# Last layer: gate and up products of seven of eight tiles from split operands in three passes, three banks emptied at once, integers made on GpSimd

### What is the reference?

```python
x = act_qdq(x)                                  # round(x / s) * s, s = max|x| / 32767, over the whole tensor
up = act_qdq(x @ lpbq_dequant(w_up).T)          # w_up, w_gate: 384 x 128, 4-bit integers times block scales
gate = act_qdq(x @ lpbq_dequant(w_gate).T)
sig = fixed_qdq_u16(jax.nn.sigmoid(gate))
gate = act_qdq(gate * sig)
o = act_qdq(gate * up)
return o @ lpbq_dequant(w_down).T
```

### Which lines change?

Tile 0 is computed as before, from f32 operands. For tiles 1 to 7 the integers `xq` and the weights are each split in two fp32r parts, high (a rounded copy) and low (what is left), and each product becomes three fp32r matmuls that add up in one bank: low weight by high x, high weight by low x, high by high. ScalarE makes the high parts, VectorE the low part of x, GpSimd the low part of the weights. Gate and up have a tensor of three banks each, which ScalarE empties with one 128x1536 instruction instead of three of 128x512. The integers of tiles 2 to 7, which VectorE made, are made by GpSimd, in place in `xT`. VectorE's loop has one subtraction and two maxima for each tile.

```diff
--- before.py
+++ after.py
@@ -2307,22 +2307,32 @@
...
-        up_first = sb("up_q", [P, W], I16)
+        up_first = wraw[:, 0:2, :].rearrange("p k c -> p (k c)").bitcast(I16)
...
-        PS = [ctx.enter_context(nc.psum_tensor(f"ps{c}_f3", [P, T4], F32)) for c in range(8)]
+        psGU = [ctx.enter_context(nc.psum_tensor(f"psGU{k}_f3", [P, NI, T4], F32)) for k in range(2)]
+        PS = [psGU[c // NI][:, c % NI, :] for c in range(2 * NI)]
+        PS += [ctx.enter_context(nc.psum_tensor(f"ps{c}_f3", [P, T4], F32))[:] for c in range(2 * NI, 8)]
+        xh, xl = sb("xh", [P, 2, T4], F32R), sb("xl", [P, 2, T4], F32R)
+        wh, wl = sb("wh", [P, 2, L3_I], F32R), sb("wl", [P, 2, L3_I], F32R)
...
         def xq(i):
-            return qb[:, i % 2, 0:T4]
+            return xT[:, i, :]
+
+        def xq_high(i):
+            return xh[:, i % 2, :]
+
+        def xq_low(i):
+            return xl[:, i % 2, :]
         NST = F3_STATS_STEPS - 1 + 5 * 3 + 3
...
@@ -2341,13 +2351,25 @@
                     pool.wait_ge(s("absmax").sem, s("absmax").at(n + 1))
                     nc.gpsimd.partition_all_reduce(gm[:, k:k + 1], amr[:, k:k + 1], P, bass.bass_isa.ReduceOp.max)\
                         .then_inc(s("gmax").sem, 1)
+                    if n:
+                        continue
+                    pool.wait_ge(s("w_high").sem, s("w_high").at(1))
+                    nc.gpsimd.tensor_tensor(wl[:], wT[:, 0:2, :], wh[:], ALU.subtract).then_inc(s("w_split").sem, 1)
+                    pool.wait_ge(s("scale_ready").sem, s("scale_ready").at(1))
+                    pool.wait_ge(s("quant").sem, s("quant").at(2))
+                    pool.wait_ge(s("xT_ready").sem, s("xT_ready").at(ITERS))
+                    for i in range(2, ITERS):
+                        nc.gpsimd.tensor_scalar(xq(i), xT[:, i, :], inv[:, X:X + 1], MAGIC, ALU.mult, ALU.add)\
+                            .then_inc(s("x_scaled").sem, 1)
+                        pool.wait_ge(s("x_scaled").sem, s("x_scaled").at(i + 1))
+                        nc.gpsimd.tensor_scalar(xq(i), xq(i), -MAGIC, None, ALU.add).then_inc(s("quant").sem, 1)
...
@@ -2367,12 +2389,24 @@
                 pe.wait_ge(s("v_ready").sem, s("v_ready").at(3))
                 pe.wait_ge(s("xT_ready").sem, s("xT_ready").at(ITERS))
                 for i in range(ITERS):
-                    pe.wait_ge(s("quant").sem, s("quant").at(i + 1))
-                    for n in range(NP):
-                        pe.wait_ge(s("hidden_b").sem, s("hidden_b").at(max(0, (i - 1) * NP + n + 1)))
-                        nc.tensor.matmul(PS[n][:], wT[:, n // NI, n % NI * P:(n % NI + 1) * P], xq(i),
-                                         start=True, stop=True).then_inc(s("hidden").sem, 1)
-                pe.wait_ge(s("hidden_b").sem, s("hidden_b").at(ITERS * NP))
+                    if i:
+                        pe.wait_ge(s("w_split").sem, s("w_split").at(1))
+                        pe.wait_ge(s("x_high").sem, s("x_high").at(i))
+                        pe.wait_ge(s("x_low").sem, s("x_low").at(i))
+                    else:
+                        pe.wait_ge(s("quant").sem, s("quant").at(1))
+                    for half in range(2):
+                        pe.wait_ge(s("hidden_b").sem, s("hidden_b").at(max(0, 2 * i + half - 1)))
+                        for n in range(NI):
+                            cols = slice(n * P, (n + 1) * P)
+                            if i:
+                                nc.tensor.matmul(psGU[half][:, n, :], wl[:, half, cols], xq_high(i), start=True, stop=False)
+                                nc.tensor.matmul(psGU[half][:, n, :], wh[:, half, cols], xq_low(i), start=False, stop=False)
+                                ins = nc.tensor.matmul(psGU[half][:, n, :], wh[:, half, cols], xq_high(i), start=False, stop=True)
+                            else:
+                                ins = nc.tensor.matmul(psGU[half][:, n, :], wT[:, half, cols], xq(0), start=True, stop=True)
+                        ins.then_inc(s("hidden").sem, 1)
+                pe.wait_ge(s("hidden_b").sem, s("hidden_b").at(2 * ITERS))
...
@@ -2415,14 +2449,24 @@
                     keep_w(k)
                 for i in range(3, ITERS):
                     keep_x(i)
+                act.wait_ge(s("v_ready").sem, s("v_ready").at(3))
+                nc.scalar.activation(wh[:], wT[:, 0:2, :], ACT.Copy).then_inc(s("w_high").sem, 1)
 
                 def scales(n):
                     act.wait_ge(s("scale_ready").sem, s("scale_ready").at(n))
+
+                def high_x(i):
+                    act.wait_ge(s("quant").sem, s("quant").at(i + 1))
+                    if i >= 3:
+                        act.wait_ge(s("hidden").sem, s("hidden").at(2 * i - 2))
+                    nc.scalar.activation(xq_high(i), xq(i), ACT.Copy).then_inc(s("x_high").sem, 1)
                 scales(1)
                 for i in range(ITERS):
-                    for n in range(NP):
-                        act.wait_ge(s("hidden").sem, s("hidden").at(i * NP + n + 1))
-                        nc.scalar.activation((gt if n < NI else up)[:, i, n % NI * T4:(n % NI + 1) * T4], PS[n][:], ACT.Copy,
+                    if i + 1 < ITERS:
+                        high_x(i + 1)
+                    for half in range(2):
+                        act.wait_ge(s("hidden").sem, s("hidden").at(2 * i + half + 1))
+                        nc.scalar.activation((up if half else gt)[:, i, :], psGU[half][:].rearrange("p n t -> p (n t)"), ACT.Copy,
                                              scale=scale[:, X:X + 1]).then_inc(s("hidden_b").sem, 1)
...
@@ -2523,8 +2567,6 @@
                 inverse(X, 1)
 
                 def quantise(i):
-                    if i >= 2:
-                        dve.wait_ge(s("hidden").sem, s("hidden").at((i - 1) * NP))
                     dve.wait_ge(s("xT_ready").sem, s("xT_ready").at(i + 1))
                     nc.vector.tensor_scalar(xq(i), xT[:, i, :], inv[:, X:X + 1], MAGIC, ALU.mult, ALU.add)\
                         .then_inc(s("x_scaled").sem, 1)
@@ -2533,14 +2575,20 @@
                 dve.wait_ge(s("ln_T").sem, s("ln_T").at(ITERS))
                 quantise(0)
                 quantise(1)
+
+                def low_x(i):
+                    dve.wait_ge(s("x_high").sem, s("x_high").at(i))
+                    if i >= 3:
+                        dve.wait_ge(s("hidden").sem, s("hidden").at(2 * i - 2))
+                    nc.vector.tensor_tensor(xq_low(i), xq(i), xq_high(i), ALU.subtract).then_inc(s("x_low").sem, 1)
                 for i in range(ITERS):
-                    dve.wait_ge(s("hidden_b").sem, s("hidden_b").at(i * NP + NI))
+                    if i + 1 < ITERS:
+                        low_x(i + 1)
+                    if i:
+                        dve.wait_ge(s("hidden_b").sem, s("hidden_b").at(2 * i))
+                        largest(U, i - 1, up[:, i - 1, :])
+                    dve.wait_ge(s("hidden_b").sem, s("hidden_b").at(2 * i + 1))
                     largest(G, i, gt[:, i, :])
-                    if i < ITERS - 1:
-                        dve.wait_ge(s("hidden_b").sem, s("hidden_b").at((i + 1) * NP))
-                        largest(U, i, up[:, i, :])
-                    if i + 2 < ITERS:
-                        quantise(i + 2)
                 dve.wait_ge(s("maxed").sem, s("maxed").at(3 * ITERS - 1))
                 inverse(G, 2)
...
```

More of the change, by code:

```diff
@@ L98 @@
     "k_proj", "k_high", "kmax", "kmax_ready", "stacked0", "stacked1", "stacked2", "stacked3", "mP_zeroed", "v_zeroed", "v_proj", "k_spread", "k_ready", "max_T", "max_ready",
-    "ones_row", "hidden_down", "w3_scales", "w3_steps", "var_half", "rstd_half", "nb_ready", "xn_act", "xn_dve", "scale_ready", "x_scaled",
+    "ones_row", "hidden_down", "w_high", "w_split", "x_low", "w3_scales", "w3_steps", "var_half", "rstd_half", "nb_ready", "xn_act", "xn_dve", "scale_ready", "x_scaled",
     "gate_int", "gated", "gs_scaled", "o_made", "o_scaled", "o_int", "spread0", "spread1", "spread2", "spread3", "scores_T", "bv_ready", "bv_proj",
@@ L2309, in layer3_ffn @@
         gate_q, sig_q, gs_q = sb("gate_q", [P, 2, W], I16), sb("sig_q", [P, 2, W], U16), sb("gs_q", [P, 3, W], I16)
-        up_first = sb("up_q", [P, W], I16)
+        up_first = wraw[:, 0:2, :].rearrange("p k c -> p (k c)").bitcast(I16)
         def up_q(r):
-            return up[:, r - 1, 0:W // 2].bitcast(I16) if r else up_first[:]
+            return up[:, r - 1, 0:W // 2].bitcast(I16) if r else up_first
         nb = sb("nb", [P, HALF])
@@ L2349, in keep_busy @@
                     for _ in range(n):
-                        nc.tensor.matmul(PS[4][:], sel[:, 0, :], sel[:, 0:4, :], start=True, stop=True)
+                        nc.tensor.matmul(PS[4], sel[:, 0, :], sel[:, 0:4, :], start=True, stop=True)
                 for k in range(3):
@@ L2401, in keep_x @@
                     act.wait_ge(s("ln_T").sem, s("ln_T").at(i + 1))
```

(8 more changed lines are left out.)

### Where does the old version spend its time?

The page is one execution under the profiler, slowest core; times in us unless marked ns, Lnnn a source line. Parts: engine busy times, 40 slices in busy tenths (PEclk is TensorE's granted clock), DMA queues, the critical chain, the costliest instruction groups (busy, mean ns, idle before and its releaser), DMA issues. The chain is left out here.

```text
span 1653.6 us, 24210 instructions
## 1 busy us (share of the span) xinstructions
PE 1466.6 (89%) x8197; PEld 1036.9 (63%) x8197; DVE 1196.7 (72%) x2579; ACT 862.4 (52%) x1606; POOL 178.7 (11%) x172
## 2 busy tenths in 40 slices
PE   5999989898699999989979999999999988979408
PEld 5778775566466666566747877667766646645207
DVE  3888886698577677568866577877786658877895
ACT  2666644677366666567632333332333237857863
POOL 3111011112000000021410000000000011130000
PEclk9999999899899999999999999999999999999858
DMA  5000000421111211152202333443354312200001
GB/s 181 1 1 1 0 1 5 119 56 43 58 58 64 110 57 58 58 171 73 58 15 103 128 128 128 188 170 131 125 186 173 153 53 68 59 20 1 0 0 52
DMA packets 37901, 126.20 MB, mean 76 GB/s; under 512 B 10269, under 2 KB 13597, under 8 KB 26782
## 3 DMA queue, kind: packets, MB, share of 16 engines
q1 hardware_dynamic: 37790, 124.78, 21.8%
HBM read 103.38 MB, written 2.49 MB: 64 GB/s over the span
## 5 line engine op out<-in xcount | busy, mean ns | idle before, releaser
L1038 DVE TENSOR_REDUCE mP_a<-psY_a 128x8 f32<-128x512 f32 x192 | 125.2, 686 | 57.7 <-PE psY_a L858 57.2
L1866 ACT ACTIVATE xsh_f<-xs_f 128x512 fp32r<-128x512 f32 x128 | 79.9, 631 | 159.6 <-DVE xs_f L2111 159.5
L774 ACT ACTIVATE probs_a<-psX_a 128x512 f32<-128x512 f32 x192 | 113.3, 597 | 54.6 <-PE psX_a L885 52.7
L1623 DVE SCALAR_TENSOR_TENSOR g_f<-psU_f,cols_f1w,t_f 128x512 f32<-128x512 f32 (+1 forms) x104 | 77.9, 749 | 61.1 <-ACT t_f L1439 59.3
L1977 PE MATMUL psX_f<-xs_f,wo_f2w 128*128 128x512 f32 x256 | 119.6, 598 | 2.1 <-DVE xs_f L2111 1.5
L885 PE MATMUL psX_a<-xs_a,ks_a 128*128 128x256 f32 x384 | 95.7, 331 | 4.4 <-ACT xs_a L763 4.4
L1524 PE MATMUL psO_f<-h_f,w_f1w 128*128 128x512 f32 x192 | 98.4, 595 | 0.4 <-DVE h_f L1635 0.4
L1439 ACT ACTIVATE t_f<-psU_f,cols_f1w 128x512 f32<-128x512 f32 (+1 forms) x104 | 71.2, 685 | 52.8 <-PE psU_f L1509 52.1
L1045 DVE RECIPROCAL heads_a<-psV_a 128x256 f32<-128x256 f32 x48 | 84.1, 1753 | 16.2 <-PE psV_a L898 16.2
L858 PE MATMUL psY_a<-ks_a,xs_a 96*128 96x256 f32 x384 | 90.1, 335 | 5.1 <-issue 2.4
L2115 DVE TENSOR_TENSOR xsl_f<-xs_f,xsh_f 128x512 fp32r<-128x512 f32 x128 | 87.8, 686 | 7.7 <-ACT xsh_f L1866 6.2
(11 more groups left out here) (436 smaller groups left out, 3865.7 us busy)
## 6 DMA issues: line engine op xcount, KB each, us to landing
spread_f<-f_routes SPq DMA_DIRECT2D x16, 1024.0 KB, 5.5
wq_f2w<-f_routes SPq DMA_DIRECT2D x16, 1024.0 KB, 4.7
wk_f2w<-f_routes SPq DMA_DIRECT2D x16, 1024.0 KB, 4.7
wv_f2w<-f_routes SPq DMA_DIRECT2D x16, 1024.0 KB, 4.7
ring_f2w<-f_routes SPq DMA_DIRECT2D x16, 1024.0 KB, 4.7
xs_a<-qh_a SPq DMA_DIRECT2D x168, 64.0 KB, 2.0
xs_a<-ql_a SPq DMA_DIRECT2D x84, 64.0 KB, 2.0
xs_a<-probs_a SPq DMA_DIRECT2D x36, 64.0 KB, 2.0
```

The source lines that it names most:

```text
L774: nc.scalar.activation(probs[:, b % 2, g, :, :], psX[g % 2][:].rearrange("p (e t) -> p e t", e=2), ACT.Exp, scale=float(dv) ** -0.5).then_ ...
L1038: nc.vector.tensor_reduce(mP[:, b % 2, h // 2, col:col + 8], psY[h % 2][:].rearrange("p (h k) -> p h k", h=8), axis=AX.X, op=ALU.max).then ...
L1623: nc.vector.scalar_tensor_tensor(g_[r, g % 2, :], psU[g % 2][r, 0, :], cols[r, k:k + 1], t3[r, g % 2, :], ALU.add, ALU.mult).then_inc(s("h ...
L1866: nc.scalar.activation(xsh[:, e % RING, :], xs[:, e % RING, :], ACT.Copy).then_inc(s("x_high").sem, 1)
```

### How fast was the old version?

| what | value |
|---|---|
| time, median of 3 (lowest, highest) | 1661.84 us (1659.64, 1661.89) |
| the profiled execution's own time | 1655.69 us |
| its span | 1653.6 us |
| busy: TensorE, weight loads | 1466.6 us (89%), 1036.9 us (63%) |
| busy: VectorE, ScalarE, GpSimd | 1196.7 us (72%), 862.4 us (52%), 178.7 us (11%) |

### What was predicted before the run?

TensorE's f32 products were taken to bound the last layer's gate/up stage. Tile 0 at 5.2 us, seven at 4.2 to 4.3 and VectorE some 2 us behind end it 4.6 us sooner: 1657.4 us, between 1654.5 and 1661.0.

### What happened to the run time?

Change in run time: -0.29%.

The kernel with the change takes 1656.11 us (median of 15 executions, 1649.61 to 1664.02), the kernel before 1660.65 us in the same measurement (15 executions, 1656.05 to 1664.5). The ratio is 0.9971 with a 95% interval of 0.9960 to 0.9983: faster by 2.8 to 6.6 us, about 4.8 us. The profiled execution has a span of 1654.7 us, longer than the 1653.6 us of before, so the two spans say nothing of the gain: the last layer's block begins at 1490.2 us in the trace of before and at 1495.3 us in that of after. In all eight traces of this study that start lies between 1490.2 and 1501.4 us, ahead of anything that the change touches. What can be compared is a length inside the block.

A forecast was written before the change was run, and what follows sets the result against it.

The forecast's parts named there:

- TensorE's price: Last layer's gate/up stage: three fp32r passes cost 0.70 us, 0.16 less than one f32 product; a tile falls 5.17 to 4.2.
- The other engines come level: Same stage, per tile: VectorE about 4.25 us with gaps, ScalarE 3.75 us, against TensorE's 4.2 us.
- That 1.55: ScalarE's eviction of three banks put at 1.55 us, from 687 ns for one bank and 1025 ns for two.
- VectorE ends the stage some 2 us behind TensorE's last up product: Stage end: VectorE's last gate maximum ends some 2 us after TensorE's last up product, about 1545.2 instead of 1549.8 us.
- GpSimd is off the path: Gate/up stage: GpSimd's two instructions take at most 3.7 us a tile and start two tiles ahead.
- The way to slower: GpSimd's two instructions over 5.5 us a tile; six tiles at 6.2 us end the stage 4 us late, 1666 us; slower 0.08.
- the sum: Gate/up stage: tile 0 at 5.2 us, seven tiles at 4.2 to 4.3 us, VectorE's end some 2 us behind; 4.6 us less.

### Why was the prediction right, and what it missed?

The prediction said 4.6 us less, 1657.4 us (4.4 us under the 1661.84 us that it started from); measured were 1656.11 us and a ratio of 0.9971 (0.9960 to 0.9983), so direction and time came as forecast. That 4.6 us stand against 4.5 us between the medians is in part luck: the stage in which the whole gain was forecast became only 3.1 to 3.5 us shorter, and one step of the forecast was wrong and left out 1.64 us of idle time of TensorE.

The main cause: the gate and up products set the pace of their stage, and three fp32r passes cost TensorE 0.69 us where one f32 product of the same size cost 0.862 us. Every later stage waits for the last gate maximum, so what the products save comes off the end: the two stages behind took 41.72 and 30.13 us before, 41.79 and 30.13 us after. The stage itself, from its first product to the reduction of the gate maxima, fell from 41.57 us to 38.03 us, and to 38.47 us in a second execution. When the f32 products were put back, without the splits that they do not need and with all else of the change kept, the stage took 42.42 us and the kernel 1662.16 us, a ratio of 1.0012 (0.9994 to 1.0031) to the kernel before: without the fp32r passes nothing of the gain is left.

Point by point:

- *TensorE's price.* Forecast 0.235 us for a pass, 4.2 us a tile; measured 0.23 us and 4.1 us, 29.5 us for the seven tiles with what was lost in starting them. Right.
- *The other engines come level, and GpSimd takes the integers off VectorE.* Forecast 4.25 us a tile on VectorE; its subtraction and two maxima came round every 4.1 us, TensorE's pace, and its maximum for the up products of tile 6 ended within 0.02 us of the last gate eviction. Forecast 3.75 us on ScalarE, with an eviction of three banks at 1.55 us (measured 1.544 us). That 1.55 was a choice: the straight line through the two rows it was taken from, 687 and 1025 ns, gives 1.36 us. Right, and needed: with the integers put back on VectorE, products and splits kept, the stage took 44.14 us, longer than before the change, because VectorE, ScalarE's copy and VectorE's subtraction then follow each other, 5.57 us a tile.
- *VectorE ends the stage some 2 us behind TensorE's last up product.* It ended 1.3 us behind it, a small miss for the better. The last gate eviction and VectorE's queue let its last maximum begin at the same moment.
- *GpSimd is off the path.* Wrong. The step counted GpSimd's instructions (forecast at most 3.7 us a tile, measured 2.3 us) and not what lies between them. Behind the all-reduce for the scale of x GpSimd stood for 7.2 us before its first ordinary instruction, the subtraction for the low weights, although its operand had been ready for 6.5 us. TensorE waited 1.64 us for it ahead of tile 1. With that all-reduce replaced by a copy the subtraction began 0.07 us after its operand, the idle time was gone and the stage took 35.70 us, 2.33 us less; its first product came 1.25 us later, as the subtraction then slowed VectorE, so 1.08 us reached the end. This is the step that failed. Up to the last gate maximum the stage was forecast 1.1 us shorter than measured: the 1.64 us, less the 0.7 us by which VectorE ended sooner, and 0.2 us more for tile 0.
- *The way to slower, GpSimd's two instructions at over 5.5 us a tile.* It did not come: 2.3 us a tile. Only for tile 2 did ScalarE wait for them once, 2.3 us, a consequence of the same late start.

The larger evictions, which the sum took as given, are no part of the gain: with each bank emptied by itself the stage took 37.00 us, 0.43 us of the 1.03 us less from a shorter wait for GpSimd. Three such evictions behind each other took 1.83 us against 1.54 us for the large one. The large one at the end of the stage, 1.55 instead of 0.70 us, cost nothing there: from the last gate product to the end of the stage both took 3.55 us, as VectorE's maxima were as late.

What the timing shows beyond the stage is not settled: the median fell by 4.5 us and the stage by 3.1 to 3.5 us. The interval, 2.8 to 6.6 us, holds both. The last piece of the kernel, the output products and additions, took 29.29 us where its first 24 products met half the clock (1.2 GHz) and 27.66 us where they did not. Either was seen with either kernel, half the clock in two of three traces with f32 products and in one of five with fp32r products; whether the change makes it rarer, and so adds to the gain, no run decides.

### What carries over to other kernels?

Where TensorE sets the pace with f32 products whose operands are used often, three fp32r passes are worth their splits (0.69 against 0.862 us here), but only if the splits and the work that fed the products find an engine that is not already level: here 0.9 us a tile of integers on VectorE, and the 0.7 us for which it then waited for ScalarE's copy, decided between a stage of 38.0 and one of 44.1 us. When work goes to an engine that was idle, look at its first instruction, at what the engine did just before and at the records of its sequencer, not only at the mean of its instructions. When the gain is a few tenths of a per cent, compare one stage of the two traces from the same event to the same event: the starts of the last block lay 11 us apart between executions, the lengths of the stage before agreed to 0.01 us.

### What did the runs show of the hardware?

- GpSimd's first ordinary instruction behind an all-reduce over the partitions began 6.75 to 7.57 us after it (five traces; a subtraction in four, a scaling in one), with no record of the engine in between; behind a copy in its place the wait was for its operand alone. At the start of the gap its sequencer has two `MODIFY_POOL_CONFIG` records in each of the five. The page GPSIMD Engine Reference of the Trainium skill, section 2.1 Instruction dispatch, says that the first call of a freshly loaded GpSimd kernel pays about 6 us for loading its code, measured from a `MODIFY_POOL_CONFIG` to the first instruction, with no instruction of it in the profile. The gap agrees in beginning with that record and in being without one of its own, and is 0.8 to 1.6 us longer. That code is loaded in it, no run here shows, and the record alone is not the price: in the kernel before, a pair of them ahead of the rounding of the weights (1454.7 us), with no all-reduce before it, was followed by that instruction within 0.1 us.
- Such a pair also stands ahead of the all-reduces that follow ordinary instructions. There GpSimd was idle for 7.8 us or more, waiting for the operand, and the all-reduce began within 0.15 us of it; what the step costs that way is not seen here.
- GpSimd's subtraction slowed VectorE when the two met: a `TENSOR_SCALAR` of 128x512 f32 took 1.93 us instead of 0.43 us and ended 0.3 us after the subtraction, while VectorE's maxima beside GpSimd's other instructions kept their 1.75 us. The same page, section 1 Specifications, says that GpSimd shares its interface to SBUF with VectorE and that they contend where VectorE works in a two-port mode or with two inputs from SBUF. The 1.93 us agree with such a contention; in which mode that instruction ran, no row here tells. It goes the other way too: GpSimd's addition for 128x512 took 1.85 to 1.97 us where it met VectorE's subtraction, 1.49 to 1.54 us elsewhere.
- Three evictions of 128x512 from PSUM in a row took 1.83 us, less than three times the 0.69 us that one of them took alone.
- The same 24 products of TensorE met the half clock, 1.2 GHz, in some executions (4.6 us, after 2.06 to 2.10 us of idle time, three traces) and ran at full clock in others (2.96 us, after 1.68 to 1.72 us and after 2.98 and 3.06 us, five traces), with either kernel. The length of the idle time does not tell the two apart.
